# A hand-placed timetable for relative-position attention with two layer-normed linears: other slots, lags and bank holds

## The chip, the cores and the metric

The kernel runs on one core of a Trainium2 chip, as a single launch. The metric is the time of that launch on the device in microseconds (us), the median of several runs. Three runs of the kernel before gave 2508.16, 2514.29 and 2514.38 us, so the median is 2514.29.

## The reference

The input is x of shape (8, 1024, 256) in float32. Two residual layers follow each other:

```python
x = x + layernorm(attn(layernorm(x)))          # 16 heads of depth 16
x = x + layernorm(layernorm(x) @ ternary(W).T * alpha + bias)

# attn, with r = clip(k - q, -64, 64) + 64
logits = einsum('bhqd,bhkd->bhqk', q, k) + einsum('bhqd,qkd->bhqk', q, embK[r])
w      = softmax(logits)
out    = einsum('bhqk,bhkd->bhqd', w, v) + einsum('bhqk,qkd->bhqd', w, embV[r])
return out.reshape(..., 256) @ Wo.T + bo
```

Keys that lie 64 or more tokens away share one embedding row on each side. Only a band of about 128 keys round the diagonal needs a row of its own.

## The kernel before, in words

**Steps.** The 16 heads form two groups of 8, the 1024 tokens form 8 tiles of 128. A step s is one tile of queries for one group of heads, 8 x 2 x 8 = 128 steps in all. Four steps make a quad. A step has two halves (`blk` 0 and 1) of four heads each.

**The stages of a step.** These are the stages that TensorE (PE) works through, with the engines behind them:

- `row_max`: for each of 4 pairs of heads and 2 halves of the keys, scores of both heads of the pair, one beside the other in two 64-row parts of the array (line 919). VectorE (DVE) reads each of the two results and takes the maximum (L1222 with the band added, or L1216). There are three PSUM tiles `scores`, so the second group that follows has to wait for DVE. In the text such a group of four (or two wide) matmuls is an R.
- `max_reduce`, `max_rows`, `max_move`: DVE joins the maxima, PE turns them into rows (L929), DVE splits them in two bf16 rows (L1235, L1237), and SyncE (SP) copies them with two DMAs into the query tile `qs` (L812). The first logits of the step wait for these DMAs.
- `weights`: for each half, eight blocks c0 to c7 of transposed logits, one for each key tile, ordered from the nearest key tile on. Each has four matmuls for four heads (L946). The two near blocks c0 and c1 also add the band with a transpose for each head (L950). ScalarE (ACT) takes the exponential of each block (L1424): c0 goes to `wl`, c1 to `wm`, c2 and c3 to `wr`, c4 to c7 to `wy`. There are two PSUM tiles `logitsT`; a block has to wait until ACT has read the block two before it. c0 to c3 are kind X, c4 to c7 kind Y.
- `weighted`: the product of weights and values, with the array split in four column parts of 32 (L970). V.X needs c0 to c3, V.Y needs c4 to c7.
- `merge` (DVE), and once for a quad `relative` (L982) and `relative_sum` (L995), both with the array in column parts, then `out_norm` (L1006).
- `band_raw` (L902, then ACT L1403 and L1404), `band_write` (SP L785) and `band_read` (SP L798, L801 to L804) bring the position part of the logits into the skewed layout over DRAM.
- The next batch's projections (`turn_x`, `project_q`, `far`, `project_k`, `project_v`) and the second linear part of finished tiles (the stages `tail_...`) are strewn between them. They share two PSUM tiles `misc`. In a tail the inverse root of the variance is taken on GpSimd (POOL, L1453 to L1463).

**What sets the order.** The program of each engine is a list that is worked out ahead, and each engine works through its list strictly in turn. `timetable()` gives each stage of each step a slot, a number: the step's start plus the number in `PLACES`. There are 8 slots in a step. `order_of(engine, slots)` sorts the stages by slot plus the engine's number in `LAG` (for the last tiles `END_LAG`). So the numbers have an effect only where they change which of two stages of one engine comes first. `with_banks` gives the stages that use a `misc` tile one of the two, and moves a stage to a later slot where both are held; `HOLD` says how many slots beyond its own a stage holds its tile. Waits on semaphores are put in for every dependence, in whatever order the lists come out. SP's list holds all DMAs, and a DMA whose wait isn't met yet holds up all that are behind it.

**Names used below.** R is a group of `row_max`; c0 to c7 are the blocks of `weights`, in `PLACES` c0 to c3 are the four numbers of `near` and c4 to c7 those of `rest`.

Of the kernel before, what the change touches and what calls it, by code (L numbers as in the profile page):

```python
# [11 lines left out]
ACT = mybir.ActivationFunctionType  # L12
# [91 lines left out]
def own_root(stage, k):  # L104
# [2 lines left out]


PLACES = {'chunk': (61.72, 71.69, 81.66, 91.62),
 'load_x': -10.051,  # L110
 'statistics': -5.34,
 'normalise': -2.6,
 'turn_x': 0.169,
 'project_q': 1.18,
 'project_v': 10.09,
 'far': 4.52,
 'write_q': 6.3,
 'project_k': 5.567,
 'write_far': 7.05,
 'write_k': 11.0,  # L120
 'first_chunk': (-99.277, -90.0, -80.0, -70.0),
 'first_statistics': (-108.7, -102.4, -101.999, -102.4),
 'first_normalise': (-103.3, -99.5, -89.5, -79.5),
 'first_stages': (-0.3, 0.47, 2.57, 4.15, 4.77, 5.8, 6.17, 6.83),
 'keys_first_stages': (0.0, 4.0, 4.8, 0.08, 3.0, 8.5, 7.3, 5.33),
 'first_load_k': (-83.61, -73.9, -63.8, -62.01),
 'first_load_q': (-89.0, -77.2, -64.627, -53.6),
 'first_raw': -54.47,
 'step': 7.2,
 'half': 3.55,  # L130
 'load_k': (-41.8, -33.8, -25.8, -17.939),
 'first_load_mk': (-83.13, -73.378, -61.695, -62.73),
 'load_mk': (-41.8, -33.7, -24.33, -20.033),
 'load_mq': -22.727,
 'first_load_mq': (-83.18, -73.73, -61.06, -50.13),
 'load_q': -33.822,
 'raw': (-28.8, -25.4),
 'band_write': (-26.51, -22.8),
 'band_read': (-22.18, -19.443),
 'row_max': (-12.49, -11.634, -10.75, -9.812, -9.01, -8.141, -7.1, -6.4),  # L140
 'max_reduce': -5.872,
 'max_rows': -4.88,
 'max_move': -5.05,
 'near': (0.0, 0.76, 0.075, 0.687),
 'rest': (1.735, 1.699, 2.423, 2.671),
 'value_x': 2.3,
 'value_y': 3.809,
 'merge': 3.2,
 'out_copy': 7.74,
 'relative': (29.57, 31.51),  # L150
 'piece_by': 0.313,
 'sum': (33.44, 34.25),
 'norm': (35.369, 36.59),
 'tail': 38.0,
 'tail_by': 8.0,
 'tail_late_by': 6.428,
 'tail_load': -1.0,
 'tail_attT': -0.821,
 'tail_wo': 1.037,
 'tail_x1': 3.115,  # L160
 'tail_norm': 4.469,
 'tail_normed': 5.5,
 'tail_x1T': 10.101,
 'tail_ff': 11.3,
 'tail_out': 13.5,
 'tail_store': 15.82,
 'end': 36.637,
 'end_by': 0.66,
 'end_stages': (0.3, 0.41, 2.11, 2.32, 3.4, 4.16, 4.7, 7.0, 6.85)}

# [97 lines left out]
def with_banks(slots):  # L268
# [12 lines left out]
    while queue:  # L281
        slot, i, planned, stage, k = queue.pop()
        chain, bank = chain_of(stage, k), None
        if slot < planned + late.get(chain, 0):
            put_back((planned + late[chain], i, planned, stage, k))
            continue
        if stage in HOLD:
            if stage == "relative" and k[2]:
# [8 lines left out]
            if stage == "relative":  # L297
                held = bank
            until[bank] = slot + (10 if stage == "relative" and k[2] < 3 else HOLD[stage])
        timed.append((slot, stage, k, bank))  # L300
# [3 lines left out]
LAG = {'PE': {},  # L304
 'SP': {},
 'DVE': {'project_v': 0.17,
         'out_norm': 0.003,
         'tail_wo': 0.127,
         'tail_x1': 0.88,
         'tail_norm': 1.4,  # L310
         'tail_normed': 3.2,
         'tail_out': 1.9},
 'ACT': {'turn_x': -0.23, 'far': 0.146, 'project_q': 0.615, 'band_raw': -0.13},
 'POOL': {'project_q': 3.4,
          'project_k': 1.916,
          'far': 2.0,
          'tail_wo': 2.621,
          'tail_x1': 1.1,
          'tail_norm': 1.79,
          'tail_ff': 1.5,  # L320
# [2 lines left out]

END_LAG = {'PE': {},
 'SP': {},
 'DVE': {'tail_wo': 0.28, 'tail_ff': 0.5, 'tail_norm': 0.22, 'tail_x1': -0.219},
 'ACT': {'tail_attT': 0.416, 'tail_x1T': 1.0},
 'POOL': {'tail_wo': 0.95, 'tail_norm': 0.35, 'tail_ff': 0.86}}


def order_of(engine, slots):


    def lag(stage, k):
# [22 lines left out]
            "project_v": "v_ready", "band_raw": "praw_ready", "max_rows": "nm_ready", "relative": "rel_ready",  # L357
            "relative_sum": "o_added", "out_norm": "attn_ready", "tail_attT": "rows_ready", "tail_x1T": "rows_ready",
            "tail_wo": "lin_ready", "tail_ff": "lin_ready", "ternary": "threshold_ready"}
HOLD = {'turn_x': -0.44,  # L360
 'project_q': 0.662,
 'project_k': 0.92,
 'far': -0.183,
 'project_v': 0.45,
 'band_raw': 0.151,
 'max_rows': 0.23,
 'relative': 0.25,
 'relative_sum': -0.12,
 'out_norm': 0.384,
 'tail_attT': -0.6,  # L370
 'tail_x1T': 0.12,
 'tail_wo': 0.75,
 'tail_ff': -0.34,
# [1190 lines left out]
```

## Time and profile before

| what | us |
|---|---|
| median of three runs | 2514.29 |
| lowest and highest | 2508.16, 2514.38 |
| the profiled execution | 2508.16 |
| its span, first to last instruction | 2506.4 |
| PE busy | 2366.6 (94%) |
| DVE busy | 2062.7 (82%) |
| ACT busy | 1533.4 (61%) |
| POOL busy | 941.3 (38%) |

The profiled execution is the fastest of the three runs, 6.1 us under the median. Between its span and its time lie 1.8 us. The granted clock of PE is 0.98 of full speed over the span, and full between 150 and 2400 us. Busy time counts overlapping matmuls once, and their ends are modelled, so it is safer to compare starts: the distance from the first matmul of one stage to the first matmul of the next.

### The profile page before, as it was taken

To read this page: it belongs to the slowest core of one execution; us is meant where nothing else is said; L and a number is where in the kernel's file an instruction comes from. 1 tells how busy PE (TensorE), PEld (TensorE's weight loads), DVE (VectorE), ACT (ScalarE), POOL (GpSimd) and SP (SyncE) were. 2 spreads that over 40 slices of the span, in tenths; PEclk is the share of its full clock that TensorE was granted. 3 is DMA by queue.
4 is the path that set the end of the run, shared out by engine and by line. 5 is a ranking of instruction groups with operands and counts; after the bars stand their busy time and mean duration, and the time that the engine had idled before them with its cause. 6 is when DMAs were issued, how large, how long until landed. Compare 5 with 4: busy or idle time off the path is not lost. (4 is left out here: it accounts for less than half of the span.)

```text
span 2506.4 us, 101028 instructions
## 1 busy us (share of the span) xinstructions
PE 2366.6 (94%) x41858; PEld 1745.9 (70%) x41858; DVE 2062.7 (82%) x5306; ACT 1533.4 (61%) x2993; POOL 941.3 (38%) x2211
## 2 busy tenths in 40 slices
PE   5499999999999999999999999999999999999995
PEld 3267777777777776777777777777777777677773
DVE  5478789987899878987899878997789987898886
ACT  2267666666666666666666666666666666666651
POOL 3001634335343354425444263443534344442024
PEclk8699999999999999999999999999999999999997
DMA  5856675667756677575756667566775667757520
GB/s 157 233 160 191 187 197 151 176 172 208 199 143 186 175 196 193 149 197 158 215 164 174 189 191 206 148 166 180 208 190 143 187 174 196 194 148 194 151 59 27
DMA packets 696145, 434.20 MB, mean 173 GB/s; under 512 B 215846, under 2 KB 695430, under 8 KB 695558
## 3 DMA queue, kind: packets, MB, share of 16 engines
q1 hardware_dynamic: 695686, 427.75, 61.6%
q8 instruction: 329, 5.39, 0.9%
q14 instruction: 130, 1.06, 0.1%
HBM read 231.91 MB, written 194.92 MB: 170 GB/s over the span
## 5 line engine op out<-in xcount | busy, mean ns | idle before, releaser
L946 PE MATMUL logitsT<-qs,ks 98*128 98x128 bf16 (+1 forms) x8192 | 879.2, 221 | 15.5 <-DMA qs<-nm 6.7
L1222 DVE CUSTOM_DVE_ANT_1 junk<-scores,bands 128x512 bf16<-128x512 f32 x988 | 679.8, 688 | 204.9 <-issue 83.9
L1424 ACT ACTIVATE wy<-logitsT 128x512 f32<-128x512 f32 x1024 | 561.6, 596 | 377.0 <-PE logitsT L946 369.7
L1216 DVE TENSOR_REDUCE maxes<-scores 128x1 f32<-128x512 f32 x1024 | 656.7, 682 | 80.8 <-PE scores L919 78.5
L946 PEld LDWEIGHTS logitsT<-qs,ks 98*128 98x128 bf16 (+1 forms) x8192 | 582.7, 99 | 192.4 <-issue 95.7
L919 PE MATMUL scores<-mks,mqs 48*128 48x256 bf16 (+6 forms) x3712 | 445.1, 289 | 24.0 <-DMA mks<-kd 12.9
L950 PE MATMUL logitsT<-ident,bands 128*128 128x128 f32 x2048 | 410.3, 278 | 0.3 <-issue 0.3
L1424 ACT ACTIVATE wr<-logitsT 128x512 f32<-128x512 f32 x512 | 313.9, 613 | 129.8 <-PE logitsT L946 128.9
L1453 POOL TENSOR_SCALAR rs<-rs 128x1 int32<-128x1 int32 (+1 forms) x217 | 46.5, 214 | 741.4 <-DVE rs L1097 734.2
L950 PEld LDWEIGHTS logitsT<-ident,bands 128*128 128x128 f32 x2048 | 292.9, 143 | 21.1 <-issue 0.5
L1458 POOL TENSOR_SCALAR rs<-rs 128x1 f32<-128x1 f32 x744 | 279.7, 379 | 64.9
L970 PE MATMUL oacc<-wy,vs 128*17 128x128 f32 (+1 forms) x9216 | 274.9, 262 | 7.7 <-ACT wy L1424 7.7
L919 PEld LDWEIGHTS scores<-mks,mqs 48*128 48x128 bf16 (+1 forms) x3712 | 139.8, 94 | 179.5 <-issue 32.6
L1424 ACT ACTIVATE wl<-logitsT 128x512 f32<-128x512 f32 x256 | 158.6, 620 | 144.8 <-PE logitsT L950 144.2
L970 PEld LDWEIGHTS oacc<-wy,vs 128*17 128x17 f32 x9216 | 206.1, 97 | 55.1 <-issue 32.6
L1463 POOL TENSOR_SCALAR rs<-rs 128x1 f32<-128x1 f32 x744 | 211.8, 287 | 66.1
L1403 ACT ACTIVATE praw<-misc 128x512 f32<-128x512 f32 x256 | 155.2, 606 | 42.3 <-DMA bs<-praw 37.4
L1245 DVE COPY_PREDICATED wm<-later,wl 128x512 f32<-128x512 int32 x224 | 172.7, 771 | 0.0
L1424 ACT ACTIVATE wm<-logitsT 128x512 f32<-128x512 f32 x256 | 153.1, 598 | 25.6 <-PE logitsT L950 6.7
L970 PE MATMUL oacc<-wr,vs 128*17 128x128 f32 (+1 forms) x4608 | 159.4, 261 | 0.0
L1404 ACT ACTIVATE praw<-misc 128x512 f32<-128x512 f32 x256 | 158.2, 618 | 0.0
L1508 POOL TENSOR_TENSOR x<-ybuf,x 128x256 f32<-128x256 f32 x60 | 49.7, 828 | 190.1 <-DVE ybuf L1303 190.1
(147 smaller groups left out, 3031.3 us busy)
## 6 DMA issues: line engine op xcount, KB each, us to landing
bs<-praw SPq DMA_DIRECT2D x256, 512.0 KB, 4.5
bands<-bs SPq DMA_DIRECT2D x224, 512.0 KB, 4.3
ks<-kd SPq DMA_DIRECT2D x64, 384.0 KB, 5.3
qs<-qd SPq DMA_DIRECT2D x112, 192.0 KB
bands<-bs SPq DMA_DIRECT2D x128, 128.0 KB, 3.0
mks<-kd SPq DMA_DIRECT2D x128, 96.0 KB, 3.9
qd<-qparts SPq DMA_DIRECT2D x60, 192.0 KB, 3.3
kd<-kparts SPq DMA_DIRECT2D x60, 192.0 KB, 2.8
```

The lines of the kernel that those rows point to most:

```text
L919: mm = e.matmul(scores[(u + side) % NSCORE][:, c % 512:c % 512 + length], mqs[i][HALF * side:HALF * side + depth, p, :], kk[HALF * side:HA ...
L946: mm = e.matmul(lt[:, j * P:(j + 1) * P], kk[0:depth, SLOT[HB * blk + j], kt * P:(kt + 1) * P], qs[i][0:depth, SLOT[HB * blk + j], :], sta ...
L950: mm = e.matmul(lt[:, j * P:(j + 1) * P], band[v % BRING][:, j, c * P:(c + 1) * P], ident[:], start=False, stop=True, is_transpose=True, s ...
L970: mm = e.matmul(oacc[32 * j:32 * j + VW, o0 + q0:o0 + q1], vs[m_ % VRING][:, int(right), kt, h, :], src, start=first and c == 0, stop=True ...
L1216: e.tensor_reduce(top, sc[:], AX.X, ALU.max).then_inc(row_maxed, 1)
L1222: e.tensor_tensor_reduce(junk[:], sc[:].rearrange("p (a c) -> p a c", a=2), banded, 1.0, LOWEST, ALU.add, ALU.max, top).then_inc(row_maxed, 1)
L1245: e.copy_predicated(right, mask.bitcast(I32), left).then_inc(merged, 1)
L1403: e.activation(dst[:, :, 0:P], src, ACT.Copy)
L1404: e.activation(dst[:, :, P:WIN], src[:, :, P - 1:P].broadcast_to([P, HB, P]), ACT.Copy).then_inc(praw_ready, 1)
L1424: e.activation(dst, src, ACT.Exp).then_inc(exp_ready, 1)
L1458: op = e.tensor_scalar(rs[k][:, 3, x:x + 1], rs[k][:, 2, x:x + 1], rs[k][:, 0, x:x + 1], rs[k][:, 2, x:x + 1], ALU.mult, ALU.mult)
L1463: op = e.tensor_scalar(rs[k][:, 2, x:x + 1], rs[k][:, 3, x:x + 1], 1.5, rs[k][:, 2, x:x + 1], ALU.add, ALU.mult)
```

## The change

50 numbers of the timetable are replaced by others. No instruction is added, removed or altered; only the order on each engine's list changes, and with it the waits. This is the core of the diff:

```diff
- 'near': (0.0, 0.76, 0.075, 0.687),
- 'rest': (1.735, 1.699, 2.423, 2.671),
+ 'near': (0.0, 0.76, 0.72, 0.98),
+ 'rest': (1.76, 2.1, 2.5, 2.77),
...
-HOLD = {'turn_x': -0.44,
+HOLD = {'turn_x': 0.06,
```

The other numbers move by less: `load_mq` from -22.727 to -21.5, `load_q` from -33.822 to -32.7, `load_x` from -10.051 to -8.23, `band_read` of the second half from -19.443 to -20.26, `tail_norm` from 4.469 to 3.5. Among the lags, `tail_wo` goes from 0.127 to 0.7 on DVE and from 2.621 to 1.8 on POOL, and `out_norm` from 0.003 to 0.7 on DVE. Six holds get longer, among them `far` (-0.183 to 0.45), `project_q` (0.662 to 1.25), `tail_attT` (-0.6 to 0.15) and `out_norm` (0.384 to 0.75).

**PE, step 42, first half, from the block after V.Y to V.X.** L946 and L950 are logits blocks (x4 is one far block, x5 a far block and the first matmul of a near one), L919 is an R, L970 is V.X. Before:

```order
L946 MATMUL logitsT<-qs,ks 128x128 x5
L950 MATMUL logitsT<-ident,bands 128x128
L946 MATMUL logitsT<-qs,ks 128x128
L950 MATMUL logitsT<-ident,bands 128x128
L946 MATMUL logitsT<-qs,ks 128x128
L950 MATMUL logitsT<-ident,bands 128x128
L946 MATMUL logitsT<-qs,ks 128x128
L950 MATMUL logitsT<-ident,bands 128x128
L919 MATMUL scores<-mks,mqs 128x128 x2
L919 MATMUL scores<-mks,mqs 128x384 x2
L946 MATMUL logitsT<-qs,ks 128x128 x8
L970 MATMUL oacc<-wl,vs 17x128 x4
```

and now, the end of the same stretch:

```order
L950 MATMUL logitsT<-ident,bands 128x128
L946 MATMUL logitsT<-qs,ks 128x128
L950 MATMUL logitsT<-ident,bands 128x128
L919 MATMUL scores<-mks,mqs 128x128 x2
L919 MATMUL scores<-mks,mqs 128x384 x2
L946 MATMUL logitsT<-qs,ks 128x128 x12
L970 MATMUL oacc<-wl,vs 17x128 x4
```

Before, c3 and c1 stand ahead of the R and c5 and c4 behind it. Now c2 and c1 stand ahead of it and three far blocks, c3, c4 and c5, stand behind it in a row.

**PE, step 41, second half, from `far` (L883) round V.X (L970) to the R behind it.** L875 is `project_k`. Before:

```order
L883 MATMUL misc<-qf,farw 32x128 x4
L946 MATMUL logitsT<-qs,ks 128x128 x8
L919 MATMUL scores<-mks,mqs 128x256 x4
L970 MATMUL oacc<-wl,vs 17x128 x4
L970 MATMUL oacc<-wm,vs 17x128 x4
L970 MATMUL oacc<-wr,vs 17x128 x8
L946 MATMUL logitsT<-qs,ks 128x128 x4
L875 MATMUL misc<-xnT,wk 128x256 x4
L946 MATMUL logitsT<-qs,ks 128x128 x4
L919 MATMUL scores<-mks,mqs 128x128 x2
L919 MATMUL scores<-mks,mqs 128x384 x2
```

and now:

```order
L883 MATMUL misc<-qf,farw 32x128 x4
L946 MATMUL logitsT<-qs,ks 128x128 x4
L919 MATMUL scores<-mks,mqs 128x256 x4
L946 MATMUL logitsT<-qs,ks 128x128 x4
L970 MATMUL oacc<-wl,vs 17x128 x4
L970 MATMUL oacc<-wm,vs 17x128 x4
L970 MATMUL oacc<-wr,vs 17x128 x8
L875 MATMUL misc<-xnT,wk 128x256 x4
L946 MATMUL logitsT<-qs,ks 128x128 x4
L919 MATMUL scores<-mks,mqs 128x128 x2
L919 MATMUL scores<-mks,mqs 128x384 x2
L946 MATMUL logitsT<-qs,ks 128x128 x4
```

The pairs of far blocks are parted: c5 has moved behind the R and stands between it and V.X, and c7 has moved behind the next R.

**SP, from the `load_k` (L722) before step 46's maxima to these maxima (L812).** L643 is `write_k`, L731 `load_mk`, L785 `band_write`, L751 `load_mq` of step 48, L772 `load_q` of step 49. Before:

```order
L722 DMA ks<-kd 96x8x256
L643 DMA kd<-kparts 128x3x256 x2
L643 DMA kd<-kparts 128x2x256 x2
L643 DMA kd<-kparts 128x256 x2
L731 DMA mks<-kd 48x4x256 x2
L785 DMA bs<-praw 128x4x256
L751 DMA mqs<-qd 48x4x128
L751 DMA mqs<-qd 3x4x128
L751 DMA mqs<-qd 48x4x128
L751 DMA mqs<-qd 3x4x128
L812 DMA qs<-nm 1x8x128 x2
```

and now:

```order
L722 DMA ks<-kd 96x8x256
L731 DMA mks<-kd 48x4x256 x2
L772 DMA qs<-qd 96x8x128
L772 DMA qs<-qd 5x8x128
L643 DMA kd<-kparts 128x3x256 x2
L643 DMA kd<-kparts 128x2x256 x2
L643 DMA kd<-kparts 128x256 x2
L785 DMA bs<-praw 128x4x256
L812 DMA qs<-nm 1x8x128 x2
L798 DMA bands<-bs 128x4x256
L751 DMA mqs<-qd 48x4x128
L751 DMA mqs<-qd 3x4x128
```

`load_mk` and `load_q` have moved ahead of `write_k`, and `load_mq` behind the maxima and the first `band_read`.

## Rows read from the trace of the kernel before

**Rows 1.** The page: span, and busy us (share) x instructions by engine.

```profile
span 2506.4 us, 101028 instructions
PE 2366.6 (94%) x41858; PEld 1745.9 (70%) x41858; DVE 2062.7 (82%) x5306; ACT 1533.4 (61%) x2993; POOL 941.3 (38%) x2211
```

**Rows 2.** Busy time of each engine in one stretch, granted clock, DMA share.

```profile
150.00:2400.00 2250.00, 2205.90 (x39880) 1635.59 (x39869) 1903.02 (x4859) 1445.79 (x2815) 873.65 (x2016) 1.00 0.65 180
```

**Rows 3.** Waits of DVE and ACT, 150 to 2400 us: total, times, longest.

```profile
DVE maxes L1216 <- PE scores L919: 70.4, 136, 1.6
ACT wy L1424 <- PE logitsT L946: 352.1, 314, 2.7
```

**Rows 4.** PE in order of time, step 42: start, us, line, count.

```profile
882.59 0.28 PE L950 MATMUL logitsT<-ident,bands 128*128 128x128 f32 x1
882.79 0.39 PE L919 MATMUL scores<-mks,mqs 51*128 51x128 bf16 x4
883.12 0.83 PE L946 MATMUL logitsT<-qs,ks 101*128 101x128 bf16 x8
883.88 0.41 PE L970 MATMUL oacc<-wl,vs 128*17 128x128 f32 x8
884.11 0.40 PE L970 MATMUL oacc<-wm,vs 128*17 128x128 f32 x8
884.33 0.62 PE L970 MATMUL oacc<-wr,vs 128*17 128x128 f32 x16
884.88 0.27 PE L929 MATMUL misc<-ident,negmax 128*8 128x128 f32 x1
884.99 0.61 PE L946 MATMUL logitsT<-qs,ks 98*128 98x128 bf16 x8
885.43 0.39 PE L902 MATMUL misc<-bandtab,qs 96*128 96x128 bf16 x4
888.62 0.22 PE L946 MATMUL logitsT<-qs,ks 98*128 98x128 bf16 x1
888.79 0.39 PE L946 MATMUL logitsT<-qs,ks 101*128 101x128 bf16 x4
889.11 1.07 PE L970 MATMUL oacc<-wy,vs 128*17 128x128 f32 x32
890.11 0.46 PE L946 MATMUL logitsT<-qs,ks 101*128 101x128 bf16 x5
```

**Rows 5.** PE's weight loads in order of time, the same stretches, idle time in brackets.

```profile
883.55 0.23 PEld L946 LDWEIGHTS logitsT<-qs,ks 101*128 101x128 bf16 x4 [0.20 <-ACT wm L1424]
889.11 0.79 PEld L970 LDWEIGHTS oacc<-wy,vs 128*17 128x17 f32 x32
890.11 0.28 PEld L946 LDWEIGHTS logitsT<-qs,ks 101*128 101x128 bf16 x5 [0.21 <-ACT wr L1424]
```

**Rows 6.** ACT in order of time, the exponentials of c1 and of c5, c4.

```profile
882.90 0.60 ACT L1424 ACTIVATE wm<-logitsT 128x512 f32<-128x512 f32 x1
883.56 1.09 ACT L1424 ACTIVATE wy<-logitsT 128x512 f32<-128x512 f32 x2
```

**Rows 7.** Waits of the weight loads, 150 to 2400 us.

```profile
PEld oacc L970 <- issue: 63.6, 293, 0.3
PEld logitsT L946 <- ACT wm L1424: 21.7, 106, 0.2
PEld scores L919 <- DVE maxes L1222: 15.3, 51, 1.1
PEld scores L919 <- DVE maxes L1216: 11.0, 44, 0.5
```

**Rows 8.** Waits of the matmuls, 150 to 2400 us.

```profile
PE logitsT L946 <- DMA qs<-nm: 6.7, 7, 1.8
```

**Rows 9.** PE at the start of step 46.

```profile
957.34 0.40 PE L902 MATMUL misc<-bandtab,qs 96*128 96x128 bf16 x4
958.86 0.23 PE L946 MATMUL logitsT<-qs,ks 98*128 98x128 bf16 x1 [1.13 <-DMA qs<-nm]
```

**Rows 10.** SP's queue ahead of it.

```profile
949.06 3.57 SPq L643 DMA_DIRECT2D kd<-kparts  x6
954.17 2.12 SPq L751 DMA_DIRECT2D mqs<-qd  x4
956.34 1.41 SPq L812 DMA_DIRECT2D qs<-nm  x2
```

**Rows 11.** Waits of DVE for POOL's root, whole span.

```profile
DVE ybuf L1303 <- POOL rs L1463: 8.3, 4, 3.5
```

More of the change, by code:

```diff
@@ L109 @@
 PLACES = {'chunk': (61.72, 71.69, 81.66, 91.62),
- 'load_x': -10.051,
+ 'load_x': -8.23,
  'statistics': -5.34,
  'normalise': -2.6,
- 'turn_x': 0.169,
+ 'turn_x': 0.25,
  'project_q': 1.18,
@@ L117 @@
  'write_q': 6.3,
- 'project_k': 5.567,
- 'write_far': 7.05,
+ 'project_k': 5.53,
+ 'write_far': 7.8,
  'write_k': 11.0,
- 'first_chunk': (-99.277, -90.0, -80.0, -70.0),
- 'first_statistics': (-108.7, -102.4, -101.999, -102.4),
+ 'first_chunk': (-100.0, -90.0, -80.0, -70.0),
+ 'first_statistics': (-108.7, -102.4, -102.27, -102.4),
  'first_normalise': (-103.3, -99.5, -89.5, -79.5),
@@ L126 @@
  'first_load_k': (-83.61, -73.9, -63.8, -62.01),
- 'first_load_q': (-89.0, -77.2, -64.627, -53.6),
+ 'first_load_q': (-89.0, -77.2, -64.9, -53.6),
  'first_raw': -54.47,
@@ L130 @@
  'half': 3.55,
[L131 to L134, printed above, removed]
+ 'load_k': (-41.8, -33.8, -25.8, -17.84),
+ 'first_load_mk': (-83.13, -73.03, -63.03, -62.73),
+ 'load_mk': (-41.8, -33.7, -25.7, -17.91),
+ 'load_mq': -21.5,
  'first_load_mq': (-83.18, -73.73, -61.06, -50.13),
- 'load_q': -33.822,
+ 'load_q': -32.7,
  'raw': (-28.8, -25.4),
  'band_write': (-26.51, -22.8),
- 'band_read': (-22.18, -19.443),
- 'row_max': (-12.49, -11.634, -10.75, -9.812, -9.01, -8.141, -7.1, -6.4),
- 'max_reduce': -5.872,
+ 'band_read': (-22.18, -20.26),
+ 'row_max': (-12.49, -11.62, -10.75, -9.88, -9.01, -8.14, -7.1, -6.4),
+ 'max_reduce': -6.0,
  'max_rows': -4.88,
  'max_move': -5.05,
- 'near': (0.0, 0.76, 0.075, 0.687),
- 'rest': (1.735, 1.699, 2.423, 2.671),
+ 'near': (0.0, 0.76, 0.72, 0.98),
+ 'rest': (1.76, 2.1, 2.5, 2.77),
  'value_x': 2.3,
- 'value_y': 3.809,
+ 'value_y': 4.12,
  'merge': 3.2,
  'out_copy': 7.74,
- 'relative': (29.57, 31.51),
- 'piece_by': 0.313,
+ 'relative': (29.57, 31.07),
+ 'piece_by': 0.37,
  'sum': (33.44, 34.25),
- 'norm': (35.369, 36.59),
+ 'norm': (35.47, 36.59),
  'tail': 38.0,
  'tail_by': 8.0,
- 'tail_late_by': 6.428,
+ 'tail_late_by': 6.5,
  'tail_load': -1.0,
[L158 to L161, printed above, removed]
+ 'tail_attT': -0.28,
+ 'tail_wo': 1.0,
+ 'tail_x1': 3.0,
+ 'tail_norm': 3.5,
  'tail_normed': 5.5,
- 'tail_x1T': 10.101,
+ 'tail_x1T': 10.15,
  'tail_ff': 11.3,
@@ L166 @@
  'tail_store': 15.82,
- 'end': 36.637,
+ 'end': 36.6,
  'end_by': 0.66,
@@ L306 @@
  'DVE': {'project_v': 0.17,
-         'out_norm': 0.003,
-         'tail_wo': 0.127,
+         'out_norm': 0.7,
+         'tail_wo': 0.7,
          'tail_x1': 0.88,
@@ L312 @@
          'tail_out': 1.9},
- 'ACT': {'turn_x': -0.23, 'far': 0.146, 'project_q': 0.615, 'band_raw': -0.13},
+ 'ACT': {'turn_x': -0.23, 'far': 0.4, 'project_q': 1.2, 'band_raw': -0.13},
  'POOL': {'project_q': 3.4,
-          'project_k': 1.916,
+          'project_k': 2.0,
           'far': 2.0,
-          'tail_wo': 2.621,
+          'tail_wo': 1.8,
           'tail_x1': 1.1,
@@ L325 @@
  'SP': {},
- 'DVE': {'tail_wo': 0.28, 'tail_ff': 0.5, 'tail_norm': 0.22, 'tail_x1': -0.219},
- 'ACT': {'tail_attT': 0.416, 'tail_x1T': 1.0},
+ 'DVE': {'tail_wo': 0.28, 'tail_ff': 0.5, 'tail_norm': 0.22, 'tail_x1': -0.12},
+ 'ACT': {'tail_attT': 0.2, 'tail_x1T': 1.0},
  'POOL': {'tail_wo': 0.95, 'tail_norm': 0.35, 'tail_ff': 0.86}}
@@ L359 @@
             "tail_wo": "lin_ready", "tail_ff": "lin_ready", "ternary": "threshold_ready"}
-HOLD = {'turn_x': -0.44,
- 'project_q': 0.662,
+HOLD = {'turn_x': 0.06,
+ 'project_q': 1.25,
  'project_k': 0.92,
- 'far': -0.183,
+ 'far': 0.45,
  'project_v': 0.45,
- 'band_raw': 0.151,
+ 'band_raw': 0.2,
  'max_rows': 0.23,
@@ L368 @@
  'relative_sum': -0.12,
- 'out_norm': 0.384,
- 'tail_attT': -0.6,
+ 'out_norm': 0.75,
+ 'tail_attT': 0.15,
  'tail_x1T': 0.12,
```

## The prediction

> **What bounds the kernel now.** I read the page's busy times first: PE is busy 94% of the span, and no other engine is near that [rows 1]. Then I cut off the start and the end. Between 150 and 2400 us PE is busy 2205.9 of 2250 us, 98%, at the full clock, and DVE 85% [rows 2]. The waits say the same from the other side: DVE and ACT wait for PE, 70 us and 352 us on their largest rows [rows 3]. So PE's list sets the time. What the change does to the time is the sum of what it does to the distances between PE's starts, as long as nobody else becomes late.
>
> A PE that is busy isn't at its peak, so I went to the order of time and read starts [rows 4]. Three kinds of lost time show there.
>
> First, a change of the array's shape. Eight far matmuls with a whole-array stage behind them take 884.99 to 885.43, 0.44 us, that is 0.055 each. Four of them with a column-split stage behind them take 888.79 to 889.11, 0.32 us, where 0.22 would do: 0.10 for the change. On the way back, V.Y's 32 matmuls take 889.11 to 890.11, 1.00 us. Inside V.X eight such matmuls take 883.88 to 884.11, 0.23, so 32 would take about 0.90: again 0.10. The R does the same, 0.33 us from 882.79 to 883.12.
>
> Second, a wait for ACT. c5 and c4 take 883.12 to 883.88, 0.76 us, where 0.44 and one change, 0.54, would do: 0.22 lost. The reason is c1. Its last matmul ends at 882.87 (882.59 and 0.28), its exponential runs 882.90 to 883.50 [rows 6], and the load for the second block starts at 883.55 after 0.20 us idle [rows 5]. So a logits tile comes free 0.03 + 0.60 + 0.05 = 0.68 us after the last matmul ends. Between 150 and 2400 us this wait is 21.7 us in 106 places [rows 7]. The wait of an R for DVE is 15.3 and 11.0 us [rows 7].
>
> Third, the maxima come late. At step 46 PE ends `band_raw` (from 957.34) and then stands 1.13 us, because the DMAs of the maxima were issued only at 956.34, behind `write_k` and `load_mq` [rows 9, 10]. That happens once a batch, 7 times and 6.7 us [rows 8].
>
> **The change, part by part.**
>
> *Shape changes on PE.* I counted in both orders of PE how often the shape differs between two matmuls in a row (whole array, two 64-row parts in L919, four column parts in L970, L982, L995 and L883): 2796 times before, 2942 times now, 146 more. They come from `near` and `rest`: the pair c5, c4 and the pair c6, c7, of which there were 240 and 213, are parted round an R or a V.X, and R and V.X no longer stand next to each other. The matmuls themselves stay the same. 146 x 0.10 = **14.6 us more**. Bounds: none at all if the drain is hidden by something I don't see, and 146 x 0.12 = 18.
>
> One rule of the Trainium skill speaks against this term. TensorE: Matmul & The Clock Gate, section "Architectural detail: the array is 16× 32×32, not 1× 128×128", says that PE's queue can pull weight loads ahead of matmuls in flight. By it alone a far block between an R and V.X would load in their shadow. The row shows the limit: the load of V.Y starts at 889.11 together with its first matmul, and the one back to L946 at 890.11 after 0.21 us idle [rows 5], and L970 has 293 such waits with no releaser, 63.6 us [rows 7]. TensorEngine Tiling (Array Packing), section "Key Properties", says that changing the tiling mode drains the engine; the trace agrees, at 0.10 us. By the first rule the sum would lack 14.6 us; that is the second rival below.
>
> *Waits for ACT.* In the order of before, nearly every half has the groups c0 c2, c3 c1, c5 c4, c6 c7 (255, 255, 240, 213 times). Now they are c2 c1 (161) or c2 c1 c3 (88), c4 c5 (79), c3 c4 (52), c3 c4 c5 (17), and singles. What each costs comes from the 0.68 us:
> - c3 right behind c1 (88 places): it needs c2's tile. c2 starts at T and ends at T + 0.39 [rows 4], so the tile is free at T + 1.07. c1 takes 4 x 0.17 after c2's 0.22 (888.62 to 888.79 is one head of a near block), so c3's load would start at about T + 0.88. A wait of 0.17, 88 x 0.17 = 15 us.
> - c5 behind c4 with no R between (79 + 17 places): it needs c3's tile, whose exponential stands behind c1's. The wait is 0 where a `max_rows` or a projection lies between c3 and c5, and up to 0.3 where nothing does. I take 0.10, 10 us.
> - c4's old wait for c1: it stays where c4 comes second behind the R (52 + 17 places), and all but goes where c3 has already waited or an R stands between. From 21.7 us to some 16, so 5 us less.
>
> Together **20 us more**. Bounds: 22 us less, if all of c4's waits go and no new one comes, and 44 us more, if 88 + 96 places wait 0.24 each.
>
> *The maxima's DMAs.* `load_mq` (2.12 us of issue) now stands behind L812 instead of ahead, and `load_mk` ahead of `write_k`, which starts at 949.06 whatever is before it, since it waits for POOL. So L812 would go at about 953 instead of 956.34, and the 1.13 us go: **6.7 us less**, at worst nothing. Step 48's `load_mq` comes that much later; it has more than a half step in hand.
>
> *DVE.* The R's stand at the same distances as before, so DVE's work for them isn't moved. Where PE comes later by itself, it waits less for DVE; of the 26 us I let 3 go: **3 us less**. `tail_norm` and `tail_x1` come nearer to the stage that feeds them through POOL's root. DVE waits there 8.3 us now in 4 places [rows 11], and DVE has 15% to spare; I take nothing, bounds 0 and 15 more.
>
> *The rest.* The longer holds move small stages of `misc` by a place or two, and the loads at the start and the stages at the end change places, with the same work. I take 0, bounds 8 to each side.
>
> **The sum.** 14.6 + 20 - 6.7 - 3 = 25 us. The profiled execution took 2508.2, so that would be 2533. It is 6 us under the median of the three runs. On the median, 2514.3 + 25 = 2539, which I take: 1.0% slower.
>
> **Rivals.**
> - *Faster, the pairs were the harm.* A far block with an R behind it gives ACT time, so c4's 21.7 us go and no new wait comes; the maxima are no longer late, 6.7 us. For it: in ACT's rows the wait comes only from two blocks in a row. Against it: 184 new places with no room either. 14.6 - 21.7 - 6.7 = -14, so 2500. It decides when c3 and c5 wait less than 0.05 us on average in their new places. 12%.
> - *The drains are hidden.* Where PE waits for ACT anyway, the shape change lies inside the wait, and the two terms don't add. Then the sum lacks the 14.6 us, and it is 2514.3 + 10.4 = 2525. For it: the waits for ACT stand behind an R more often than not. Against it: at 883.12 both are there, and 0.54 of the 0.76 us is without the wait. 15%.
> - *Much slower.* The blocks c3 c4 c5 push V.X back, R's bunch up in the steps 2 and 3 of a quad, and DVE is held by POOL's root too. 14.6 + 44 + 15 - 7 = 67, so 2581. For it: DVE is at 85% and works strictly in turn, so a stall on POOL reaches the next R. Against it: the spacing of the R's is the same. 13%.
> - The forecast, 10 to 45 us more, has 60%.
>
> **How the numbers follow.** A measurement of this kernel tells about 0.3% (7.5 us) from no change; the three runs themselves differ by 6. The forecast and the last rival are slower by more than that, except for the lowest part of the forecast, and half of the second rival is: 0.57 + 0.13 + 0.07, about 0.77. Faster takes most of the first rival, 0.10. The same gets the rest, 0.13. The range reaches down into the second rival and the edge of the first, and up to the last one: 2509 to 2578.
>
> **What would show it.** The weight loads' rows "issue" for L970, L919 and L946 grow together by about 146 places of 0.2 us idle. PEld L946 waits for ACT `wr` where c3 follows c1, and for `wm` less often than 106 times. PE no longer waits for qs<-nm. In the order of time, three far blocks in a row take more than 0.66 + 0.10 us. Wrong would be: L970's and L946's "issue" rows grow and the span doesn't; a wait of R for DVE that grows beyond 26 us; or a stall at L812 that moved to another batch position instead of going.

## The result, and the profile after

The changed kernel took 2573.5 us (median of four runs, 2567.5 to 2575.2), the kernel before 2511.2 in the same comparison. The ratio is 1.0241, with a 95% interval of 1.0221 to 1.0261: 62 us slower. The forecast was 25 us slower, so the side was right and the size two and a half times too small. The time lies inside the stated range (2509 to 2578), but only because that range reached up to the last rival; of the forecast itself, 10 to 45 us more, it lies outside.

The page of the changed kernel, the span and the busy times (to be read beside [rows 1]):

```profile
span 2568.1 us, 101028 instructions
...
PE 2413.4 (94%) x41858; PEld 1747.5 (68%) x41858; DVE 2072.1 (81%) x5306; ACT 1564.0 (61%) x2993; POOL 955.9 (37%) x2211
```

Spans stand 61.7 us apart, PE's busy time only 46.8 us. The shares moved by two points at most, and no engine's rose. The page alone says nothing of the cause. The stretch from 150 to 2400 us holds fewer instructions now (x38842 on PE, against x39880 in [rows 2]):

```profile
150.00:2400.00 2250.00, 2190.02 (x38842) 1593.93 (x38844) 1866.89 (x4754) 1438.19 (x2747) 888.24 (x2016) 1.00 0.64 176
```

Its clock is full in both, so the loss isn't the clock. Waits of the weight loads in the same stretch of the changed kernel (total us, times, longest), for comparison with [rows 7]:

```profile
PEld logitsT L946 <- issue: 138.6, 637, 0.5
PEld logitsT L946 <- ACT wr L1424: 54.4, 224, 0.4
PEld oacc L970 <- issue: 42.3, 203, 0.6
...
PEld scores L919 <- DVE maxes L1216: 24.9, 69, 1.0
PEld scores L919 <- DVE maxes L1222: 23.2, 55, 1.3
PEld logitsT L946 <- ACT wm L1424: 21.2, 93, 0.3
```

and two rows of the kernel before that [rows 7] doesn't show:

```profile
PEld logitsT L946 <- issue: 91.0, 425, 0.2
PEld logitsT L946 <- ACT wr L1424: 17.6, 81, 0.3
```

The waits of L946 for `wr`, that is for the tiles of c2 and c3, went from 17.6 to 54.4 us; those for `wm` stayed. The waits of an R for DVE went from 26 to 48 us.

**An account by starts.** These rows overlap with work, so I made an account of PE's own clockwork. For each kind of neighbours (line, columns, place in the group) I took the 20th percentile of the distance between two starts, over both kernels, as the distance without a wait. A kind that never occurs without a wait is therefore booked in the base, wait and all. The sum of these over the whole order is the base, and what a distance has beyond it goes to the semaphore for which the second matmul waits. From the first to the last matmul it is 2488.7 us before and 2550.1 now, 61.5 more:

| part of the distance between PE's starts | before | now | more |
|---|---|---|---|
| base (with all shape changes) | 2131.3 | 2144.7 | 13.5 |
| L946 for ACT's exponentials | 34.4 | 64.8 | 30 |
| R for DVE's maxima | 51.2 | 69.6 | 18 |
| V for ACT's exponentials | 8.7 | 4.2 | -4.5 |
| first block of a step, for the maxima's DMAs | 10.4 | 6.5 | -4 |
| no semaphore, and all others (the rest of the 61.5) | | | 8 |

### The profile page after: what moved, and what is told of

It reads as the page before. It is cut to its first block, busy times and chain, and to the rows that moved or that the text cites. A ratio compares the mean times of both kernels' runs of the same rounds, so it can differ in the third digit from the quotient of the medians.

```text
span 2568.1 us, 101028 instructions
## 1 busy us (share of the span) xinstructions
PE 2413.4 (94%) x41858; PEld 1747.5 (68%) x41858; DVE 2072.1 (81%) x5306; ACT 1564.0 (61%) x2993; POOL 955.9 (37%) x2211
## 4 chain that ended last, share of the span: by engine, by line
PE 54%; DVE 13%; issue 4%; ACT 3%; POOL 1%; DMA 0%; SPq 0%; DVEq 0%; ACTq 0%; POOLq 0%
PE logitsT L946 13%; PE oacc L970 12%; PE scores L919 7%; PE logitsT L950 6%; DVE junk L1222 4%; DVE maxes L1216 4%; PE misc L1034 3%; PE misc L875 3%; PE misc L995 2%; PE misc L892 2%; PE misc L902 1%; ACT wr L1424 1%; PE misc L982 1%; DVE stats L1092 1%; PE misc L1006 1%
## 5 line engine op out<-in xcount | busy, mean ns | idle before, releaser
L946 PE MATMUL logitsT<-qs,ks 98*128 98x128 bf16 (+1 forms) x8192 | 915.7, 221 | 21.8 <-ACT wr L1424 8.8
L1424 ACT ACTIVATE wy<-logitsT 128x512 f32<-128x512 f32 x1024 | 581.4, 597 | 332.3 <-PE logitsT L946 321.1
L946 PEld LDWEIGHTS logitsT<-qs,ks 98*128 98x128 bf16 (+1 forms) x8192 | 562.4, 99 | 274.9 <-issue 150.4
L1216 DVE TENSOR_REDUCE maxes<-scores 128x1 f32<-128x512 f32 x1024 | 656.5, 682 | 93.8 <-PE scores L919 92.5
L919 PE MATMUL scores<-mks,mqs 48*128 48x256 bf16 (+6 forms) x3712 | 448.5, 289 | 36.8 <-DVE maxes L1216 12.6
L1424 ACT ACTIVATE wr<-logitsT 128x512 f32<-128x512 f32 x512 | 305.3, 596 | 200.2 <-PE logitsT L946 191.6
L950 PE MATMUL logitsT<-ident,bands 128*128 128x128 f32 x2048 | 410.6, 278 | 0.0
L950 PEld LDWEIGHTS logitsT<-ident,bands 128*128 128x128 f32 x2048 | 293.2, 143 | 20.6
L1458 POOL TENSOR_SCALAR rs<-rs 128x1 f32<-128x1 f32 x744 | 282.7, 383 | 64.9
L970 PE MATMUL oacc<-wy,vs 128*17 128x128 f32 (+1 forms) x9216 | 275.2, 262 | 4.5 <-ACT wy L1424 4.0
L919 PEld LDWEIGHTS scores<-mks,mqs 48*128 48x128 bf16 (+1 forms) x3712 | 138.9, 94 | 196.9 <-DVE maxes L1222 30.2
L1463 POOL TENSOR_SCALAR rs<-rs 128x1 f32<-128x1 f32 x744 | 219.6, 298 | 66.1
L970 PEld LDWEIGHTS oacc<-wy,vs 128*17 128x17 f32 x9216 | 206.2, 97 | 53.1 <-issue 34.7
L970 PE MATMUL oacc<-wr,vs 128*17 128x128 f32 (+1 forms) x4608 | 159.3, 261 | 0.0
L902 PE MATMUL misc<-bandtab,qs 96*128 96x128 bf16 x1024 | 100.3, 220 | 20.3 <-ACT praw L1404 14.5
```

The costliest lines, as they stand in the source:

```text
L919: mm = e.matmul(scores[(u + side) % NSCORE][:, c % 512:c % 512 + length], mqs[i][HALF * side:HALF * side + depth, p, :], kk[HALF * side:HA ...
L946: mm = e.matmul(lt[:, j * P:(j + 1) * P], kk[0:depth, SLOT[HB * blk + j], kt * P:(kt + 1) * P], qs[i][0:depth, SLOT[HB * blk + j], :], sta ...
L950: mm = e.matmul(lt[:, j * P:(j + 1) * P], band[v % BRING][:, j, c * P:(c + 1) * P], ident[:], start=False, stop=True, is_transpose=True, s ...
L970: mm = e.matmul(oacc[32 * j:32 * j + VW, o0 + q0:o0 + q1], vs[m_ % VRING][:, int(right), kt, h, :], src, start=first and c == 0, stop=True ...
L1216: e.tensor_reduce(top, sc[:], AX.X, ALU.max).then_inc(row_maxed, 1)
L1424: e.activation(dst, src, ACT.Exp).then_inc(exp_ready, 1)
```

## The experiments

All of them were timed against the kernel before on the same chip. Ratios are given with their 95% intervals. The microseconds below are differences of the medians unless it is said otherwise; what the ratio gives can differ from them by up to 4 us. Where a diff leaves lines out, that is marked by `...`.

**Which numbers carry it.** First the places of the logits blocks and all the rest, each alone.

w_only:

```diff
- 'near': (0.0, 0.76, 0.075, 0.687),
- 'rest': (1.735, 1.699, 2.423, 2.671),
+ 'near': (0.0, 0.76, 0.72, 0.98),
+ 'rest': (1.76, 2.1, 2.5, 2.77),
```

> The kernel before with the new numbers of near and rest alone. The change made the kernel 62 us slower. Theory W (the places of the logits blocks carry it): 40 to 60 us slower than before, with 117 shape changes more on PE (2913 against 2796, about 12 us) and the rest in PE's waits for ACT and DVE. Theory D (the DVE, POOL and bank numbers carry it, by late R's): under 25 us slower.

Measured: 1.0156 (1.0136 to 1.0176), 38 us slower.

w_back, the changed kernel:

```diff
- 'near': (0.0, 0.76, 0.72, 0.98),
- 'rest': (1.76, 2.1, 2.5, 2.77),
+ 'near': (0.0, 0.76, 0.075, 0.687),
+ 'rest': (1.735, 1.699, 2.423, 2.671),
...
- sp.wait_ge(logits_ready, n("logits_ready", "weights", ps_, HB * pblk + HB - 1, "X"))
+ sp.wait_ge(logits_ready, max(n("logits_ready", "weights", ps_, HB * pblk + j, "X") for j in range(2)))
```

> The changed kernel with the old numbers of near and rest; band_read waits for the last reader of the old band tile (c0 or c1) instead of for c3, since c1 now comes after c3. It has 92 shape changes more than before, from the other numbers of row_max. Theory W: within 20 us of before. Theory D: 35 us or more slower than before.

Measured: 1.0182 (1.0160 to 1.0205), 45 us slower. So neither theory holds alone. The other numbers, which the forecast had taken at about nothing, cost as much as the blocks' places when they stand alone. And the two don't add: 38 + 45 = 83, against 62.

near_only:

```diff
- 'near': (0.0, 0.76, 0.075, 0.687),
+ 'near': (0.0, 0.76, 0.72, 0.98),
```

> The kernel before with the new near alone: c2 goes behind the R, c3 behind c1. Only 10 shape changes more (1 us). If waits for ACT are the larger part: 20 to 35 us slower, seen as waits of the L946 weight loads for wr. If shape changes are what counts: within 5 us of before.

Measured: 1.0155 (1.0134 to 1.0175), 38 us slower, more than the 20 to 35 expected. It has 10 shape changes more and a base that is 1 us smaller, so this is wholly waiting. The weight loads' waits of near_only:

```profile
PEld logitsT L946 <- ACT wr L1424: 80.4, 312, 1.1
...
PEld scores L919 <- DVE maxes L1222: 17.9, 67, 0.4
...
PEld scores L919 <- DVE maxes L1216: 9.2, 38, 0.3
```

By the account L946's waits for ACT went from 34 to 94 us and R's for DVE from 51 to 42. About a sixth of what ACT costs came back from DVE.

rest_only:

```diff
- 'rest': (1.735, 1.699, 2.423, 2.671),
+ 'rest': (1.76, 2.1, 2.5, 2.77),
```

> The kernel before with the new rest alone: 107 shape changes more, c5 and c7 parted from c4 and c6, c4's wait for c1 as before. If a shape change costs 0.10 us and nothing else happens: 11 us slower. If R's come at worse distances for DVE as well: 20 us or more, with more waits of the L919 loads for maxes. If the pairs were the harm: faster than before.

Measured: 1.0087 (1.0066 to 1.0107), 21 us slower. This run prices a shape change: 107 more, and the base grew by 10.3 us, 0.096 us each. The other 11 us are waits: R's for DVE 51 to 71 us, L946's for ACT 35 to 23. The pairs were not the harm. The weight loads of rest_only:

```profile
PEld scores L919 <- DVE maxes L1216: 25.8, 79, 0.5
PEld scores L919 <- DVE maxes L1222: 20.0, 58, 1.9
```

Then the other numbers, in four groups.

rowmax_only:

```diff
- 'row_max': (-12.49, -11.634, -10.75, -9.812, -9.01, -8.141, -7.1, -6.4),
+ 'row_max': (-12.49, -11.62, -10.75, -9.88, -9.01, -8.14, -7.1, -6.4),
```

> The kernel before with the new row_max numbers alone (-11.62, -9.88, -8.14). On PE the only effect is that in some halves the R behind V.X stands between c6 and c7 instead of behind c7: 69 shape changes more. Changing the other numbers without near and rest made the kernel 46 us slower. Theory R (where the R's stand decides how often PE waits for DVE): 15 to 30 us slower, 7 from shape changes and the rest as waits of the L919 loads. Rival (a shape change costs 0.10 us and nothing more): 7 us slower.

Measured: 1.0039 (1.0022 to 1.0055), 9 us slower. The base grew by 6.7 us for 69 shape changes, 0.097 each, the R's waits by 16, and V's waits fell by 9. The sum is nearer to the rival (7 us) than to theory R.

dve2_only:

```diff
- 'max_reduce': -5.872,
+ 'max_reduce': -6.0,
...
- 'relative': (29.57, 31.51),
- 'piece_by': 0.313,
+ 'relative': (29.57, 31.07),
+ 'piece_by': 0.37,
...
- 'tail_norm': 4.469,
+ 'tail_norm': 3.5,
...
-         'out_norm': 0.003,
-         'tail_wo': 0.127,
+         'out_norm': 0.7,
+         'tail_wo': 0.7,
...
```

> The kernel before with the new numbers for max_reduce, relative, norm, the tails and the lags of DVE and POOL, without those of row_max. 31 shape changes more (3 us). If DVE is held by POOL's root or by stages that now come sooner: 10 to 25 us slower, seen as more waits of L919 for maxes and of DVE for POOL. If DVE's 15% to spare hide it: within 5 us of before.

Measured: 1.0092 (1.0069 to 1.0116), 23 us slower, 3.5 of it in the base and 24 in R's waits for DVE.

sp_only:

```diff
...
- 'load_mq': -22.727,
+ 'load_mq': -21.5,
...
- 'load_q': -33.822,
+ 'load_q': -32.7,
...
- 'band_read': (-22.18, -19.443),
+ 'band_read': (-22.18, -20.26),
...
- sp.wait_ge(logits_ready, n("logits_ready", "weights", ps_, HB * pblk + HB - 1, "X"))
+ sp.wait_ge(logits_ready, max(n("logits_ready", "weights", ps_, HB * pblk + j, "X") for j in range(2)))
```

> The kernel before with the new numbers for the loads, band_read and write_far alone; band_read waits for c1 or c0 instead of c3. The order on PE is unchanged. By the prediction's third term: 7 us faster, since the maxima's DMAs are no longer behind load_mq. If the SP queue is now held up elsewhere: up to 10 us slower.

Measured: 0.9996 (0.9985 to 1.0007), no difference. The waits of the matmuls in sp_only, beside [rows 8]:

```profile
PE misc L902 <- DMA qs<-qd: 7.0, 5, 2.3
```

The waits for the maxima, 6.7 us, are gone, as forecast. But `band_raw` (L902) now stands 7.0 us for `load_q`, which comes later too. The kernel before has no such wait. The gain was given back in the next stage that needs a DMA.

misc_only:

```diff
...
- 'ACT': {'turn_x': -0.23, 'far': 0.146, 'project_q': 0.615, 'band_raw': -0.13},
+ 'ACT': {'turn_x': -0.23, 'far': 0.4, 'project_q': 1.2, 'band_raw': -0.13},
...
-HOLD = {'turn_x': -0.44,
- 'project_q': 0.662,
+HOLD = {'turn_x': 0.06,
+ 'project_q': 1.25,
...
- 'far': -0.183,
+ 'far': 0.45,
...
- 'tail_attT': -0.6,
+ 'tail_attT': 0.15,
```

> The kernel before with the new holds, ACT's lags, and turn_x, project_k and the first chunks' numbers alone. No shape change more. By the prediction, which took nothing for it: within 5 us of before. Rival (longer holds delay projections and tails until others wait for them): 8 us or more slower.

Measured: 1.0036 (1.0025 to 1.0048), 8 us slower, with no shape change more. The account books 6 us of it in the base, and one pair of neighbours holds them. In the kernel before, and in the changed one too, a block of logits stands between `turn_x` (L865) and the next `band_raw` (L902). In misc_only, once a batch, this block stands ahead of `turn_x`, and `band_raw` comes right behind it and waits for ACT's copy:

```profile
1815.73 0.60 PE L865 MATMUL misc<-ident,xc 128*128 128x128 f32 x4
1817.02 0.40 PE L902 MATMUL misc<-bandtab,qs 96*128 96x128 bf16 x4 [0.69 <-ACT xnT L1365]
```

The step from the one to the other is 0.96 us, 7 times, and since the pair never occurs without the wait, it counts as base. So these 6 us are not work of PE's. Nor are they all lost: from `project_v` to `band_raw` it takes 3.30 us there against 3.07 in the kernel before, 1.6 us in all. Where the other 6 of the 8 us go stays open. The changed kernel has the order of before in this place, w_back that of misc_only: so some of w_back's 45 us isn't part of the 62.

Four runs split dve2_only further.

tailnorm_only:

```diff
- 'tail_norm': 4.469,
+ 'tail_norm': 3.5,
```

> The kernel before with tail_norm at 3.5 instead of 4.469 and nothing else. The order on PE is the same; DVE's statistics of x1 (and POOL's root of them) come sooner. In the run with all the tail and lag numbers, which was 23 us slower, DVE waited 14 times for POOL's x1, 11.8 us, where the kernel before has no such wait. Theory (these waits hold up the R's behind them): 8 to 14 us slower, with the same 14 waits. Rival (DVE has time to spare, and the 23 us come from the lags): within 3 us.

Measured: 0.9988 (0.9978 to 0.9999), no slower at all. This is the most instructive miss. DVE does stand as the theory says:

```profile
DVE stats L1092 <- POOL x L1508: 11.8, 14, 0.9
```

and R's waits for DVE grew by 15 us in the account (51.5 to 66.6). The same row of 11.8 us stands in the changed kernel. But V's wait for ACT shrank by 5.5 and the wait for the maxima's DMAs by 3, and the rest was made up in places that the account can't name. A wait for DVE costs nothing where PE would have spent the same time at the next semaphore.

lags_only:

```diff
-         'out_norm': 0.003,
-         'tail_wo': 0.127,
+         'out_norm': 0.7,
+         'tail_wo': 0.7,
...
-          'project_k': 1.916,
+          'project_k': 2.0,
...
-          'tail_wo': 2.621,
+          'tail_wo': 1.8,
```

> The kernel before with the new lags of DVE and POOL and nothing else (out_norm and tail_wo later on DVE, tail_wo sooner on POOL). The order on PE is the same. If the order of R's maxima against the short stages on DVE is what counts: 5 to 12 us slower, as waits of the L919 loads for maxes. Rival (tail_norm alone does it): within 3 us.

Measured: 1.0027 (1.0011 to 1.0042), 3 us slower by the medians (2516.0 against 2512.6) and 7 by the ratio. The interval leaves out no difference, but the size is uncertain.

tails_only:

```diff
- 'max_reduce': -5.872,
+ 'max_reduce': -6.0,
...
- 'tail_attT': -0.821,
+ 'tail_attT': -0.28,
...
- 'tail_norm': 4.469,
+ 'tail_norm': 3.5,
...
```

> The kernel before with the new numbers of the tail stages' places, end and max_reduce, lags and relative as before. 38 shape changes more (4 us). All of these with relative and the lags cost 23 us, the lags alone 7, tail_norm alone nothing. If the places of the tails among the R's matter (tail_attT moves across an R): 10 to 16 us slower. If relative does it: under 6 us.

Measured: 1.0046 (1.0031 to 1.0061), 10 us slower: 4.2 in the base for 38 shape changes, and 21 more in R's waits for DVE, less 4.5 and 7 in those of V and of the maxima.

relative_only:

```diff
- 'relative': (29.57, 31.51),
- 'piece_by': 0.313,
+ 'relative': (29.57, 31.07),
+ 'piece_by': 0.37,
...
- 'norm': (35.369, 36.59),
+ 'norm': (35.47, 36.59),
```

> The kernel before with the new numbers of relative, piece_by and norm alone, 7 shape changes more. The second part of relative now follows the first sooner and one more piece stands ahead of c0. If this holds up PE or DVE at a quad's end: 5 to 12 us slower. Otherwise within 3 us.

Measured: 1.0015 (0.9995 to 1.0035). The interval holds both no difference and 5 us or more, so it is inconclusive. By the ratios the lags (7), the tails (12) and relative (4) make up dve2_only's 23 us; by the medians they are 3, 10 and 4, 17 of 23.

**Are the waits paid?** Six runs cut the work behind a wait in both kernels, and ask whether the gap between them shrinks. They leave work out, a quarter of the keys in the maxima, or the exponentials of two of four heads in c2 and c3, so they price a wait and are no kernels to use.

before_maxcut and after_maxcut:

```diff
- e.tensor_reduce(top, sc[:], AX.X, ALU.max).then_inc(row_maxed, 1)
+ e.tensor_reduce(top, sc[:, 0:256], AX.X, ALU.max).then_inc(row_maxed, 1)
```

> The kernel before, but the maximum of the second half of the keys (L1216) reads 256 of its 512 columns, so the maxima leave out a quarter of the keys: about 0.3 us of DVE less for each of 1024. PE waits 51 us of its starts for row_maxed. If that wait is the price it looks like: 25 to 50 us faster than before. If PE's time is filled by the next wait instead: under 10 us faster.

> The changed kernel with the same cut of L1216 (the maxima leave out a quarter of the keys). The change added 18 us of waits for row_maxed to PE. If these are part of the 62 us, the gap between the two cut kernels is 40 to 48 us. If they only stand where another wait would stand: the gap stays 58 us or more.

The cut takes L1216 from 682 to 416 ns:

```profile
L1216 DVE TENSOR_REDUCE maxes<-scores 128x1 f32<-128x256 f32 x1024 | 384.4, 416 | 148.0 <-PE scores L919 140.7
```

Measured: before_maxcut 0.9852 (0.9827 to 0.9877), 33 us faster; after_maxcut 1.0055 (1.0038 to 1.0072). The medians are 2479.4 and 2526.7, a gap of 47 instead of 62; by the ratios it is 51 instead of 60.5. So 10 to 15 us of the change hang on DVE's time, and the intervals of the ratios together leave some 9 us to either side: that there is a part is shown, its size only roughly. In the kernel before R's waits for DVE are paid for the most part: the account has 51.5 to 17.5 us for them in before_maxcut, and 33 were gained (37 by the ratio).

before_expcut and after_expcut:

```diff
+ if c in (2, 3):
+     dst, src = dst[:, 0:256], src[:, 0:256]
  e.activation(dst, src, ACT.Exp).then_inc(exp_ready, 1)
...
+ e.memset(wr[:, :, 256:512], 1.0)
```

> The kernel before, but the exponentials of c2 and c3 cover 256 of their 512 columns (two of the four heads are left out), so a tile of theirs comes free about 0.25 us sooner. PE's waits here are mostly c4's for c1, which is not cut but stands behind c3 on ACT. Expected: 3 to 10 us faster than before.

> The changed kernel with the same cut of c2's and c3's exponentials. Its new waits are c3 for c2's tile (0.16 us each) and c5 for c3's (0.24 to 0.42 us each). If these are part of the 62 us: the gap to the cut kernel before falls from 62 to 35 to 42 us. If PE only waits there instead of elsewhere: the gap stays 55 us or more.

Measured: before_expcut 0.9986 (0.9973 to 0.9999), after_expcut 1.0139 (1.0118 to 1.0161). The medians are 2509.8 and 2548.5, a gap of 39. By the ratios it is 38 instead of 60.5, so either way 22 to 23 us of the change, give or take 8, hang on how long c2's and c3's exponentials take, and the kernel before has almost nothing there. Its c4 waits for c1, which isn't cut. The weight loads of after_expcut:

```profile
PEld logitsT L946 <- ACT wm L1426: 34.2, 110, 0.4
...
PEld logitsT L946 <- ACT wr L1426: 9.8, 39, 1.3
```

The `wr` waits went from 54.4 to 9.8 us, but those for `wm` (c1) rose from 21.2 to 34.2: PE comes to c1's tile sooner. Still 25 us were gained against the changed kernel.

before_bothcut and after_bothcut have both edits.

> The kernel before with both cuts (L1216 reads 256 of 512 columns; the exponentials of c2 and c3 cover 256 of 512). The first cut alone gave 33 to 37 us, the second 4. Expected: 33 to 45 us faster than before.

> The changed kernel with both cuts. The gap was 62 us, with the first cut 47, with the second 39. If the two kinds of waits are separate parts of it: a gap of 20 to 28 us is left, of which 14 are the 146 shape changes. If the waits stand in for each other: the gap stays at 35 us or more.

Measured: 0.9859 (0.9825 to 0.9892) and 0.9988 (0.9976 to 1.0000). The medians are 2475.5 and 2508.1, a gap of 33, between the two expectations. Taken one by one the cuts close 10 to 15 and 23 us, together 28 to 29 (62 to 33), so they may be mostly separate parts, with some overlap: the noise of 9 us or so doesn't let the overlap be told. By the account the 33 that are left hold the base's 13.5, 12.5 more for R (15.5 and 28.0) and 11 more for ACT (32.1 and 43.0), less 5 for V and 6 for the maxima. The cuts don't take these waits away whole.

## Why the prediction was right or wrong

**That PE sets the time** held. Nobody else became the bound; the shares of the page hardly moved.

**The shape changes** were right in size: 14.6 forecast, 13.5 in the base. rest_only and rowmax_only give 0.096 and 0.097 us each, with 107 and 69 changes. The distances between two starts say the same without any account: from one far block's matmul to the next it is 0.055 us, to an R 0.151, to a V 0.149. The Trainium skill says in TensorE: Matmul & The Clock Gate, section "Architectural detail: the array is 16× 32×32, not 1× 128×128", that PE's queue can pull weight loads ahead of matmuls in flight; here that doesn't hide the changes. The trace agrees with the Trainium skill, TensorEngine Tiling (Array Packing), section "Key Properties", that changing the tiling mode drains the engine. Two things were off around the term. It laid all 146 changes to `near` and `rest`; these alone make 117, and `row_max` alone makes 69. And the weight loads' rows "issue" did not grow together: L946's grew, from 425 to 637 places, L970's and L919's fell, from 293 to 203 and from 131 to 103.

**The waits for ACT** were the right mechanism, with two terms mis-sized in opposite directions. The forecast was 20, the account has 26 (30 and -4.5), and the cut shows 22 to 23 for c2's and c3's tiles.

- c3 right behind c1 waits 0.16 us, as worked out (0.17): 14 us in the 88 places, 15 forecast.
- c5 was the mis-sized term: 10 us forecast, at 0.10 in 96 places. It measures 0.24 (10.0 us in 41 places), 0.42 (7.2 in 17) and 0.38 (6.1 in 16), and nothing in the other 22, so 23 us. Another 4.5 us come in 31 places where `max_rows` lies between c4 and c5, which the forecast had taken at 0.
- c4's loss went down by more than the 5 us forecast: 22.5 us in 117 places before, 10.5 in 54 now with c1, R and c3 ahead.

PE at three far blocks in a row, changed kernel, step 42 (start, us):

```profile
905.55 0.39 PE L919 MATMUL scores<-mks,mqs 51*128 51x128 bf16 x4
905.88 0.83 PE L946 MATMUL logitsT<-qs,ks 101*128 101x128 bf16 x8
906.97 0.40 PE L946 MATMUL logitsT<-qs,ks 101*128 101x128 bf16 x4 [0.26 <-ACT wr L1424]
907.29 0.41 PE L970 MATMUL oacc<-wl,vs 128*17 128x128 f32 x8
```

and its weight loads of c4 and c5:

```profile
906.31 0.23 PEld L946 LDWEIGHTS logitsT<-qs,ks 101*128 101x128 bf16 x4 [0.20 <-ACT wm L1424]
906.96 0.23 PEld L946 LDWEIGHTS logitsT<-qs,ks 101*128 101x128 bf16 x4 [0.43 <-ACT wr L1424]
```

and ACT's exponentials of c2, c1 and c3:

```profile
905.16 0.59 ACT L1424 ACTIVATE wr<-logitsT 128x512 f32<-128x512 f32 x1
905.66 0.60 ACT L1424 ACTIVATE wm<-logitsT 128x512 f32<-128x512 f32 x1
906.32 0.60 ACT L1424 ACTIVATE wr<-logitsT 128x512 f32<-128x512 f32 x1
```

Twelve matmuls take 1.41 us where 0.66 and one change, 0.76, would do. 0.65 us are lost, in two waits: c4 for c1, and c5 for c3. The prediction gave a reason for c5's wait, that c3's exponential stands behind c1's, and that isn't what happens here. c3's matmuls start from 905.88, so the last ends at about 906.27, and its exponential starts at 906.32, as soon as it can. In the 17 and the 16 places it starts 0.04 us after c3's end, and c5 follows 0.69 us after that end, the 0.68 us of the prediction. Only in the 41 and the 31 places does c1's exponential hold it up, by 0.10 us. So c5 waits because c3 used the same tile and little stands between: c4, 0.22 us of work, and in some places an R or a small stage. The prediction had the 0.68 us and applied it to c3; for c5 it took a third of an upper bound instead of doing the same sum.

**The DVE step failed.** It said that the R's stand at the same distances as before, and took 3 us less. The account has 18 us more, and the cut of L1216 shows 10 to 15. The prediction named this itself as a sign of being wrong: a wait of R for DVE beyond 26 us; the rows show 48. I had compared the order of R's among PE's large stages in quads with an R behind each group, and not in the others, nor what DVE does between two R's. One place shows it whole. `value_y` went from 3.809 to 4.12, so that in the second half of some steps an R stands right behind c0, with that one near block between it and the R ahead of it. At every 16th step, from 23 on, DVE is busy with the next batch's statistics there. PE there, changed kernel, step 39:

```profile
846.19 0.39 PE L919 MATMUL scores<-mks,mqs 48*128 48x256 bf16 x4
...
847.31 0.39 PE L919 MATMUL scores<-mks,mqs 51*128 51x512 bf16 x1
848.68 0.39 PE L919 MATMUL scores<-mks,mqs 51*128 51x512 bf16 x1 [0.98 <-DVE maxes L1222]
```

and DVE in the same time:

```profile
845.97 0.74 DVE L1092 BATCH_NORM_STATS2 stats<-xc 128x6 f32<-128x256 f32 x2
846.75 0.40 DVE L1095 BATCH_NORM_AGGREGATE mv<-stats 128x2 f32<-128x6 f32 x2
847.18 0.17 DVE L1097 TENSOR_SCALAR rs<-mv 128x2 f32<-128x2 f32 x1
847.26 0.42 DVE L1247 TENSOR_TENSOR wm<-wl,later 128x256 f32<-128x256 f32 x1
847.59 0.42 DVE L1248 SCALAR_TENSOR_TENSOR wm<-later,wm 128x256 f32<-128x256 f32 x1
847.93 0.68 DVE L1222 CUSTOM_DVE_ANT_1 junk<-scores,bands 128x512 bf16<-128x512 f32 x1
```

The R issued at 846.19 is read only from 847.93 on, since statistics and a merge stand ahead of it in DVE's list. The next R's second matmul, which needs the tile, comes 1.36 us late, 7 times, 9.6 us in all. Before, V.Y stood there, 1.0 us of PE's work, and PE waited 0.8 us in all 7 together. `value_y` was not run alone, but w_only has the new `near` and `rest` with the old `value_y`, and in its trace V.Y is still in this place:

```profile
843.17 1.09 PE L970 MATMUL oacc<-wy,vs 128*17 128x64 f32 x64
844.19 0.74 PE L919 MATMUL scores<-mks,mqs 51*128 51x512 bf16 x2
```

The two matmuls of the R stand 0.35 us apart there instead of 1.36. So 1 us in each of the 7 places comes with V.Y's move, 7 of the 18 us. DVE with a fifth of its time free still holds PE up where two R's come close. In which places the other 11 us arise stays open.

**The maxima's DMAs.** The mechanism was right: the 6.7 us are gone, in sp_only and in the changed kernel. The term was wrong, at least alone: sp_only gained nothing, since the saving came back as a wait for `load_q`. In the changed kernel that wait is 1.4 us (2 times).

**The rest** was taken at nothing, without a row behind it, and wasn't nothing when run alone: holds and ACT lags 8 to 9 us, lags of DVE and POOL 3 to 7, tails 10 to 12. The tail's price is again R's waiting for DVE. These prices hold in the order of before and don't add up in the changed kernel, as 38 + 45 against 62 shows; there the account leaves 8 us without a semaphore or in small stages, and their cause is open.

**The rivals.** The last one, much slower at 2581, came nearest in size, and by luck as much as by reason. Of its mechanism, R's that come close and DVE that reads them late did happen. Its 44 us of waits for ACT did not (26), and DVE's stall behind POOL, 11.8 us, cost nothing in tailnorm_only. rest_only speaks against the hidden drains, since 107 changes show as 10.3 us of starts there, and against the harmful pairs, since it was 21 us slower without them. The forecast's chance of 60% was too high for a sum with three terms (the R's distances, POOL's root, the rest) that had been taken near zero without a row behind them.

## What to carry to other kernels

Where one engine is full and waits for two others in turn, price a new order by every pair of neighbours: how long since the tile was last used, what stands ahead of its reader on the reader's own list, and whether the array changes shape. DVE's share of 81% did not keep R's from waiting where its work came in bunches. Waits in such an account don't add up to time by themselves: cut the work behind a wait in both kernels, and see how much of the gap closes.

## What the runs showed of the hardware

- PE's distances between starts are almost free of noise: a change of the array's shape costs 0.096 to 0.097 us in two kernels with 107 and 69 more of them.
- A PSUM tile that ACT reads whole is free for PE's next matmul 0.69 us after the last matmul's end, where nothing holds ACT up: 0.04 to the exponential, 0.60 for it, 0.06 to the next matmul (33 places).
- Shortening DVE's read from 512 to 256 columns saves 266 of 682 ns (682 to 416), not half.
- An extra 11.8 us of DVE standing for POOL, with 15 us more of PE waiting for DVE, left the kernel's time unchanged (0.9988, 0.9978 to 0.9999).
